# A decoder layer on one core: Silu from expert chunk 10, routing powers on Pool, and constant matmuls in idle steps

### What is the reference?

```python
x = x + attn(layernorm(x), sink_bias, Wq, bq, ...)        # 8 heads, window 32
x = x + xattn(layernorm(x), ctx, ctx, Wq, Wk, Wv, Wo)      # 16 heads of 8, 512 keys
# experts: flat = layernorm(x), 512 tokens; E = 8, I = 256, two chosen of a token
scores = softmax(flat @ router_weight.T + router_bias)
topk_w, topk_idx = top_k(scores, 2)
gu = einsum('th,ehn->ten', flat, gate_up_proj) + gate_up_bias
gate = minimum(gu[..., :I], 7); up = clip(gu[..., I:], -7, 7)
act = (up + 1) * gate * sigmoid(1.702 * gate)
down = einsum('tei,eih->teh', act, down_proj) + down_bias
x = x + (down[chosen] * topk_w).sum()
```

### What does the change do?

Silu takes over at chunk 10 instead of 20, with its table loaded there; DVE's closing product of chunks 10 to 19 goes, and Pool's product takes Silu's result in its place. DVE makes the product of chunks 18, 19 and 20. The exponentials of the second batch's routing become powers of e on Pool (2 x 8 columns), which take their place in Pool's stream ahead of its next own product, and the selection of batch 1 moves behind chunk 20. TensorE gets nine multiplications of constants: five around the last windowed outputs, and two in each of steps 8 and 9, the last four behind a wait for the first residual.

```diff
@@ -46,7 +46,9 @@
 FFN_FROM = STEPS
 EPS = 1e-5
 GATE = 1.702
-SILU_FROM = 20
+SILU_FROM = 10
+BASE = float(np.exp(1.0))
+SHARED = (18, 19, 20)
 ONES2 = float(np.uint32(0x3F803F80).view(np.float32))
 MASKED = -1e30
 PAIRS1 = H1 // 2
@@ -94,6 +96,7 @@
         mv = sb("mv", [P, 3, NT, 2])
         veps = sb("veps", [P, 3, NT])
         mhalf = sb("mhalf", [P, 2])
+        base = sb("base", [P, 2, NE])
         rstd = sb("rstd", [P, 3, NT])
         xn = sb("xn", [P, 3, NT, D])
         xnT1 = sb("xnT1", [P, B, SPAN])
@@ -321,14 +324,26 @@
                 pool.wait_ge(act_ready, n - 1)
             nc.gpsimd.tensor_tensor(gu3[:, n % 2, :], g1[:, n % 2, :], u3[:, n % 2, :], ALU.mult).then_inc(gu3_ready, 1)
 
+        def silu_times_up(pool, n):
+
+            m, c = n // NC, n % NC
+            pool.wait_ge(u3_ready, n + 1)
+            pool.wait_ge(th_ready, n + 1)
+            if n - 1 in SHARED:
+                pool.wait_ge(silu_act_ready, n - SILU_FROM)
+            if c == 0:
+                pool.wait_ge(dn_ps, m - AHEAD + 1)
+            nc.gpsimd.tensor_tensor(act_sb[:, m % AHEAD, c, :], th[:, n % 2, :], u3[:, n % 2, :], ALU.mult).then_inc(silu_act_ready, 1)
+
         @block.gpsimd
         def _(pool):
             nc.gpsimd.memset(mhalf[:, :], -0.5).then_inc(half_ready, 1)
+            nc.gpsimd.memset(base[:, :, :], BASE).then_inc(half_ready, 1)
             nc.gpsimd.memset(kparts[:, TERMS:SLOTS, :].rearrange("p a b -> p (a b)").bitcast(fp32), ONES2).then_inc(ones_ready, 1)
             nc.gpsimd.memset(qparts[:, TERMS:SLOTS, :].rearrange("p a b -> p (a b)").bitcast(fp32), 0.0).then_inc(ones_ready, 1)
             nc.gpsimd.memset(nmq[:, :, :, :, :, :].rearrange("p a b c d e -> p (a b c d e)").bitcast(fp32), 0.0).then_inc(ones_ready, 1)
             nc.gpsimd.memset(vaug[:, NKT:, :, :], 0.0).then_inc(vaug_clear, 1)
-            pool.wait_ge(half_ready, 1)
+            pool.wait_ge(half_ready, 2)
             for b in range(B):
 
                 pool.wait_ge(var_ready, b + 1)
@@ -365,19 +380,18 @@
                         split_max(pool, u)
                 if k == 3:
                     split_max(pool, UNITS - 1)
-                    for chunk in range(Y2_CHUNK):
+                    for chunk in range(SILU_FROM):
                         gate_times_up(pool, chunk)
+                    for chunk in range(SILU_FROM, Y2_CHUNK):
+                        silu_times_up(pool, chunk)
                 pool.wait_ge(var_ready, B + 1 + k)
                 nc.gpsimd.tensor_tensor(rstd[:, n, 2 * b:2 * b + 2], veps[:, n, 2 * b:2 * b + 2], mhalf[:, 0:2], ALU.pow).then_inc(rstd_ready, 1)
-            for n in range(Y2_CHUNK, SILU_FROM):
-                gate_times_up(pool, n)
-            for n in range(SILU_FROM, NX * NC):
-                m, c = n // NC, n % NC
-                pool.wait_ge(u3_ready, n + 1)
-                pool.wait_ge(th_ready, n + 1)
-                if c == 0:
-                    pool.wait_ge(dn_ps, m - AHEAD + 1)
-                nc.gpsimd.tensor_tensor(act_sb[:, m % AHEAD, c, :], th[:, n % 2, :], u3[:, n % 2, :], ALU.mult).then_inc(silu_act_ready, 1)
+            for n in range(Y2_CHUNK, NX * NC):
+                if n == ROUTER_CHUNK - 1:
+                    pool.wait_ge(lg_ready, B)
+                    nc.gpsimd.tensor_tensor(ex[:, 2:4, :], base[:, :, :], lg[:, 2:4, :], ALU.pow).then_inc(ex_ready, 1)
+                if n not in SHARED:
+                    silu_times_up(pool, n)
 
 
         @block.scalar
@@ -446,7 +460,7 @@
                 if kind == "cwT":
                     act.wait_ge(m7_full, k + 1)
                     nc.scalar.activation(cwT[:, cols], ps[0:NE, M7, 0:S], ACT.Copy).then_inc(m7_read, 1)
-                if kind == "router":
+                if kind == "router" and b == 0:
                     act.wait_ge(lg_ready, b + 1)
                     nc.scalar.activation(ex[:, 2 * b:2 * b + 2, :], lg[:, 2 * b:2 * b + 2, :], ACT.Exp).then_inc(ex_ready, 1)
 
@@ -518,6 +532,9 @@
                 if n >= 2:
                     act.wait_ge(u3_ready, n - 1)
                 nc.scalar.activation(u1[:, n % 2, :], ps[:, 2 + n % 2, 0:S], ACT.Identity, bias=bias_u).then_inc(u1_ready, 1)
+                if n == SILU_FROM:
+                    act.wait_ge(half_ready, 1)
+                    nc.scalar.activation(warm[:, :], mhalf[:, 0:1], ACT.Silu)
 
             for g in range(LAST + 1):
                 for kind, k in uses_at(g):
@@ -536,9 +553,6 @@
                 if n in LATE:
                     single(*LATE[n])
                 expert_half(n)
-                if n == SILU_FROM:
-                    act.wait_ge(half_ready, 1)
-                    nc.scalar.activation(warm[:, :], mhalf[:, 0:1], ACT.Silu)
             half_tanh(NX * NC - 1)
 
 
@@ -722,10 +736,12 @@
                 nc.vector.tensor_tensor(cw[:, tt, :], hw[:, 0, tt, :], hw[:, 1, tt, :], ALU.add).then_inc(cw_ready, 1)
                 dve.wait_ge(cw_ready, b + 1)
 
-                halves = SILU_FROM // NC - NE if b else NE
-                if b:
-                    nc.vector.tensor_scalar(cwh[:, tt, halves:], cw[:, tt, halves:], 1.0 / GATE, None, ALU.mult)
-                link(nc.vector.tensor_scalar(cwh[:, tt, 0:halves], cw[:, tt, 0:halves], 0.5, None, ALU.mult))
+                halves = min(max(SILU_FROM // NC - NE * b, 0), NE)
+                if halves < NE:
+                    last = nc.vector.tensor_scalar(cwh[:, tt, halves:], cw[:, tt, halves:], 1.0 / GATE, None, ALU.mult)
+                if halves > 0:
+                    last = nc.vector.tensor_scalar(cwh[:, tt, 0:halves], cw[:, tt, 0:halves], 0.5, None, ALU.mult)
+                link(last)
 
             single("q2", 0)
             turn_p(3)
@@ -753,11 +769,22 @@
                 nc.vector.tensor_scalar(u3[:, n % 2, :], u1[:, n % 2, :], -6.0, 8.0, ALU.max, ALU.min).then_inc(u3_ready, 1)
                 if 1 <= n <= SILU_FROM:
                     activate(n - 1)
+                if n - 1 in SHARED:
+                    silu_times_up(n - 1)
 
             def expert_chunk(n):
                 expert_half(n)
                 if n in COMBINES:
                     combine(COMBINES[n])
+
+            def silu_times_up(n):
+
+                m, c = n // NC, n % NC
+                dve.wait_ge(th_ready, n + 1)
+                dve.wait_ge(silu_act_ready, n - SILU_FROM)
+                if c == 0:
+                    dve.wait_ge(dn_ps, m - AHEAD + 1)
+                nc.vector.tensor_tensor(act_sb[:, m % AHEAD, c, :], th[:, n % 2, :], u3[:, n % 2, :], ALU.mult).then_inc(silu_act_ready, 1)
 
             def activate(n):
 
@@ -814,7 +841,7 @@
                 expert_chunk(n)
                 if n == Y2_CHUNK:
                     normalise(2, x2, tiles_of(1), 6)
-                if n == ROUTER_CHUNK:
+                if n == ROUTER_CHUNK + 1:
                     top_two(1)
             for m in range(12, NX):
                 combine(m)
@@ -1000,7 +1027,10 @@
             single("xn2", 0)
             single("q2", 0)
             outputs1(2)
+            pe.wait_ge(m7_read, use["q2", 0] + 1)
+            keep_clock(M7, 2)
             outputs1(3)
+            keep_clock(M7, 3)
 
             def row_waits(g):
 
@@ -1125,6 +1155,10 @@
                 scores(g)
                 if 2 <= g < LAG2:
                     keep_clock(5, 5 if X1_STEP < g <= X1_STEP + 2 else 2)
+                if g == LAG2:
+                    pe.wait_ge(x1_ready, B)
+                if LAG2 <= g < LAG2 + LAGV:
+                    keep_clock(6, 2)
                 if LAG2 + LAGV <= g < STEPS + LAG2 + LAGV:
                     weighted_values(g - LAG2 - LAGV)
                 for kind, k in uses_at(g):
```

### What does the profiler show before the change?

How to read it: one execution, slowest core, us unless ns; L and a number is a source line. 1 busy time by engine, 2 the same in 40 slices (tenths; PEclk the granted TensorE clock), 3 DMA queues, 4 the chain that set the end, 5 groups by cost and what they waited for, 6 DMA issues and landing times.

```text
span 143.7 us, 3204 instructions
## 1 busy us (share of the span) xinstructions
PE 124.3 (87%) x1133; PEld 76.3 (53%) x1134; DVE 115.2 (80%) x290; ACT 81.6 (57%) x180; POOL 43.4 (30%) x85
## 2 busy tenths in 40 slices
PE   5899888468957995997999899999899899699991
PEld 2256666333222342443453454555687698489991
DVE  6467797879997796997999688564889997997873
ACT  3035713930146785996979598784544657556530
POOL 8351002027240202022021224432443662454640
PEclk9999999999996899999999999999999999999999
DMA  4999508654770024020000000000000000010001
GB/s 112 358 325 367 163 7 157 137 85 66 138 146 18 0 45 71 12 35 9 0 5 11 0 0 5 5 0 0 5 0 0 5 0 0 0 37 0 2 5 37
DMA packets 8256, 8.49 MB, mean 59 GB/s; under 512 B 809, under 2 KB 6321, under 8 KB 8241
## 3 DMA queue, kind: packets, MB, share of 16 engines
q1 hardware_dynamic: 7952, 7.47, 21.6%
q10 hardware_dynamic: 288, 0.82, 1.9%
HBM read 4.75 MB, written 0.26 MB: 35 GB/s over the span
## 4 chain that ended last, share of the span: by engine, by line
PE 51%; DVE 22%; DMA 11%; ACT 6%; issue 6%; POOL 1%; SPq 0%; DVEq 0%; ACTq 0%; POOLq 0%
PE ps L1065 9%; PE ps L1080 9%; PE ps L1083 8%; DMA qst<-nmp 7%; PE ps L1104 6%; DVE m L788 5%; PE ps L1038 4%; PE ps L1022 4%; DVE xbo L780 3%; ACT pT L482 3%; DMA xs<-x 3%; DMA qst<-qparts 2%; DVE stats L559 2%; PE ps L884 1%; DVE xn L571 1%
## 5 line engine op out<-in xcount | busy, mean ns | idle before, releaser
L788 DVE TENSOR_REDUCE m<-ps 128x2 f32<-128x1024 f32 x32 | 38.1, 1219 | 4.0 <-PE ps L1022 3.7
L482 ACT ACTIVATE pT<-ps 128x512 f32<-128x512 f32 x64 | 34.5, 590 | 9.9 <-PE ps L1038 9.7
L1022 PE MATMUL ps<-kst,qst 64*128 64x512 bf16 x64 | 18.6, 391 | 5.1 <-DMA qst<-nmp 3.1
L322 POOL TENSOR_TENSOR big<-big 128x256 f32<-128x256 f32 x20 | 15.6, 780 | 21.4 <-DVE big L753 21.4
L1080 PE MATMUL ps<-xnT,wexp 128*128 128x256 f32 x64 | 20.2, 397 | 1.8 <-DVE big L750 1.8
L520 ACT ACTIVATE big<-ps,bup 128x256 f32<-128x256 f32 x32 | 15.0, 469 | 11.2 <-PE ps L1083 10.9
L1065 PE MATMUL ps<-pT,vaug 128*32 128x256 f32 x256 | 21.3, 406 | 0.0
L1038 PE MATMUL ps<-qst,kst 64*128 64x256 bf16 x128 | 19.2, 278 | 0.3 <-ACT pT L482 0.2
L1083 PE MATMUL ps<-xnT,wexp 128*128 128x256 f32 x64 | 19.0, 379 | 0.0
L750 DVE TENSOR_SCALAR big<-ps,w 128x256 f32<-128x256 f32 x32 | 15.3, 477 | 2.7 <-PE ps L1080 2.2
L1104 PEld LDWEIGHTS ps<-wexp,big 128*128 128x128 f32 x128 | 15.9, 192 | 1.1 <-issue 0.6
(11 more groups left out here) (135 smaller groups left out, 166.0 us busy)
## 6 DMA issues: line engine op xcount, KB each, us to landing
wexp<-gu SPq DMA_DIRECT2D x1, 2048.0 KB, 11.6
kst<-kparts SPq DMA_DIRECT2D x16, 128.0 KB, 3.2
qst<-qparts SPq DMA_DIRECT2D x16, 64.0 KB, 2.5
ctx_sb<-ctxT ACTq DMA_DIRECT2D x1, 512.0 KB, 5.0
w<-pack SPq DMA_DIRECT2D x1, 412.0 KB, 5.5
w<-pack ACTq DMA_DIRECT2D x1, 290.0 KB, 3.7
xs<-x SPq DMA_DIRECT2D x2, 128.0 KB, 4.6
out<-xbo SPq DMA_DIRECT2D x2, 128.0 KB, 1.8
```

The lines of the kernel that those rows point to most:

```text
L322: nc.gpsimd.tensor_tensor(gu3[:, n % 2, :], g1[:, n % 2, :], u3[:, n % 2, :], ALU.mult).then_inc(gu3_ready, 1)
L482: nc.scalar.activation(pT2[:, g % RING, 1 - k:4:2, :], psb(4 + k).rearrange("p (j q) -> p j q", j=2), ACT.Exp, scale=float(HD2) ** -0.5).t ...
L788: nc.vector.tensor_reduce(m2[:, qt, 2 * pair:2 * pair + 2], ps[:, s2_bank(g):s2_bank(g) + 2, :], AX.X, ALU.max, negate=True).then_inc(m2_r ...
L1022: last = mm(psb(s2_bank(g) + s), qst[half, pair, b, qt * P:(qt + 1) * P], kst[half, pair, b * SK:(b + 1) * SK], start=True, stop=True)
```

### What were the times without the change?

| | |
|---|---|
| time, median of 3 runs | 144.89 us (143.81 to 145.54) |
| the profiled execution | 145.51 us, span 143.7 us |
| TensorE matmul busy | 124.3 us, 87% |
| DVE busy | 115.2 us, 80% |
| ScalarE busy | 81.6 us, 57% |
| Pool busy | 43.4 us, 30% |
| chain that ended last | PE 51%, DVE 22%, DMA 11%, ACT 6%, issue 6%, Pool 1% |

### Faster or slower?

New time over old: 0.9912, so faster.

The changed kernel takes 143.7 us (median of 13) against 144.94 us for the kernel before (median of 13 beside it): ratio 0.9912, 95% interval 0.9882 to 0.9941, so about 1.3 us, or 0.9%, faster: a small gain, but the interval excludes a ratio of 1. The execution profiled took 144.38 us, with a span of 142.6 us.

The account below looks back on a forecast made before the run. It took TensorE to bound both stretches: attention's chain of waits goes through it, and it is busy 14.4 of 15 us in the experts. From 144.89 us, gains of 1.1 and 0.3 us gave 143.5 us, range 142.3 to 145.2.

Parts of the forecast that it names:

- TensorE's clock in attention: Attention, 40 to 48 us: the granted clock of 0.79 rises; about 1.1 of its 1.3 us reaches the end.
- What the fall costs: Attention, 40 to 48 us: two weighted-value sets lose 2 x 0.44 us, other matmuls 0.4 us, some 1.3 us.
- Two chances in three that the fall goes: Attention, 40 to 48 us: chance that the added constants remove the clock dip; where it stays, 0.3 us gained.
- the constants cost nothing of their own: Attention and before: constant matmuls fall where TensorE waits for DVE or a transfer, so their own time costs nothing.
- The experts, 0.3 us gained: Experts: savings on DVE and ScalarE, less the table load's delay, put at 0.3 us gained.
- The load of Silu's table: Ahead of the second output projection: the 1.28 us load precedes the copy leading to it, about 0.5 us late.
- Everything else in the experts: Experts: DVE loses near 3 us of work, but with TensorE busy 14.4 of 15 us under 1 us returns.
- The selection one chunk later: Experts, batch 1: TensorE's 1.36 us wait is not removed; the next chunk's gate sum waits instead.
- The way to a slower time: Experts: Pool's power grows with columns to 4 to 5.5 us, selection 1 to 2 us late; slower 0.08.

### Why was the prediction right?

The forecast was 143.5 us, a gain of 1.4 us: 1.1 us from TensorE's clock in attention and 0.3 us from the experts. The kernel came out at 143.7 us. The time was right and so was its main cause; the small term came out near nothing, as forecast, only because two errors in it cancel, and that was luck.

**The cause of the gain is TensorE's clock.** In the kernel before, the granted clock was 0.79 in the mean from 40 to 48 us, and eight matmuls of the attention weights by the values took 1.08 us instead of 0.64. With the nine constant multiplications it was 1.00, and the matmuls took 0.64 us. Added to the kernel before and nothing else, the nine constants brought 143.25 us, ratio 0.9876 (0.9826 to 0.9925), the whole gain and perhaps more. All the other changes without the constants brought 144.65 us, ratio 0.9968 (0.9925 to 1.0011), which can't be told from none. Nor do constants that leave a fall standing bring a gain that can be told from none: with four of the nine the changed kernel took 145.01 us (0.9923 to 1.0026), with the other five 145.33 us (0.9994 to 1.0135).

**What the fall costs** was put at some 1.3 us, of which 1.1 us would reach the end. In the traces the query product behind the slow stretch starts 1.07 us earlier (47.74 to 46.67 us), and that difference is there again at 97 us (1.07 us, by the weighted values that start at 97.44 before and 96.37 after). That the two are equal is partly chance: in between the difference is up to 1.67 us, since TensorE's waits for the transfers of maxima differ (1.49 and 0.91 us at one of them, 0.91 and 1.39 us at the next). Inside the slow stretch, from the first set of weighted values to the query product, 2.99 us became 1.93; the two sets make up 0.88 us of that 1.06, as forecast. The rest is 0.18 us where 0.4 us was put for score and query matmuls: the query matmuls took 0.72 us before and 0.70 us after, so they hardly ran slow. Executions of the kernel before agree: of those that the ratio compares, the ones in which the clock fell have a median of 145.1 us, the four in which it held 143.9 us, 1.2 us apart. The step held in kind and about in size: TensorE is on the chain that sets the end, so what its clock loses there isn't made up.

**Two chances in three that the fall goes** were given, and it went: the mean clock was 0.998 or more in 11 of 13 executions. But the forecast reckoned with one place to fall at, 40 to 48 us, and there are two. The timeline of TensorE before the fall, in the kernel before, shows only short waits:

```profile
40.63 0.39 PE L1022 MATMUL ps<-kst,qst 64*128 64x512 bf16 x1 [0.73 <-DMA qst<-nmp]
...
42.00 0.37 PE L1022 MATMUL ps<-kst,qst 64*128 64x512 bf16 x1 [0.69 <-DVE m L788]
...
43.85 0.28 PE L973 MATMUL ps<-msk,nmq 128*32 128x128 bf16 x2 [0.81 <-ACT xnT L440]
```

None is over 0.81 us, but they follow one another, and the engine is busy 0.69 of 2 us from 40 to 42 us. Filling just these steps, with four constants, moved the fall to 33 us (clock 0.63 from 32 to 36 us) and left the time at 145.01 us. Filling just the stretch at 28 to 31 us, with five, left the fall at 44 to 48 us (clock 0.58) and the time at 145.33 us. So the kernel has two stretches behind which the clock can fall. It need not: in the trace of the kernel before, TensorE is busy 2.13 of 4 us from 28 to 32 us and the clock held behind that, while with the four constants it was busy 2.17 of these 4 us and the clock fell. Why one execution falls there and another doesn't wasn't tested.

The Trainium skill, on the page "TensorE: Matmul & The Clock Gate", section "HAM oscillation — how this bites in real kernels", tells of a clock that drops behind a long wait for a transfer, so that the matmuls behind it start at the lower level. The traces agree that it drops behind waits, with 0.57 to 0.63 as means of the 4 us around a fall; but here many short waits went ahead of it, not one long one.

**That the constants cost nothing of their own,** since they fall into waits of TensorE, held, nearly. The turning of the normalised second input behind two of them started at 43.13 instead of 42.60 us, but its copy stood behind exponentials on ScalarE in any case and moved only from 43.41 to 43.55 us.

**The experts, 0.3 us gained,** is a term that came out small, as forecast, but as the difference of two larger ones that were both put too low. From the copy of the last head outputs to the last burst of down products the traces show 36.34 us in the kernel before and in the one with the constants alone, 36.26 to 36.27 us in the changed kernel and in the three with its experts and fewer constants, and 34.97 us where the table load was moved once more. So:

- The load of Silu's table, moved ahead of ScalarE's copy of o2T (the turned attention outputs of batch 1, which the second output projection multiplies), was said to make that copy about 0.5 us late. It cost 1.30 us: put into the 1.20 us for which ScalarE waits for the up sum of chunk 10, it let the projection start without a wait of TensorE, and the kernel took 142.44 us, ratio 0.9823 (0.9754 to 0.9892). The 0.5 us fit the timeline of before, where TensorE's turning of o2T starts 0.91 us behind the start of the up part's bias on ScalarE (104.52 and 103.61 us), so that much of the load would have been over when the copy was due. In the changed kernel that distance is 0.11 us, and the copy waits for nearly the whole load.
- Everything else in the experts was said to bring under 1 us, as TensorE is busy 14.4 of 15 us there. It brought 1.37 us, 0.57 us of it behind the second output projection, where DVE's busy time from 104.5 to 119.5 us fell by 1.59 us in the changed kernel; which of the changes there brought it no run shows. The other 0.80 us lie ahead of the turning of o2T, in a stretch that the prediction leaves out: from the copy of the last head outputs to the turning are 3.92 us before and 3.12 after. There DVE's product of chunk 8, a chunk that the change leaves as it was, started at the same time as a Pool product and took 1.00 us; in the changed kernel it starts 0.22 us ahead of Pool's and takes 0.42 us. These are the rows of DVE and Pool, first of the kernel before:

```profile
102.14 0.30 DVE L753 TENSOR_SCALAR big<-big 128x256 f32<-128x256 f32 x1 [0.45 <-ACT big L520]
102.58 1.00 DVE L769 SCALAR_TENSOR_TENSOR big<-big 128x256 f32<-128x256 f32 x1
...
102.57 0.72 POOL L322 TENSOR_TENSOR big<-big 128x256 f32<-128x256 f32 x1 [0.85 <-DVE big L753]
```

and then of the changed kernel:

```profile
101.07 0.29 DVE L769 TENSOR_SCALAR big<-big 128x256 f32<-128x256 f32 x1 [0.46 <-ACT big L534]
101.28 0.42 DVE L796 SCALAR_TENSOR_TENSOR big<-big 128x256 f32<-128x256 f32 x1
...
101.50 0.79 POOL L325 TENSOR_TENSOR big<-big 128x256 f32<-128x256 f32 x1 [0.85 <-DVE big L769]
```

  Before, the product starts 0.44 us behind the clamp ahead of it and not 0.21 us, though neither the tanh nor the Pool product that it reads was late. That 0.23 us and the 0.58 us of the longer product make up about the 0.80 us. What held its start isn't shown, so this part of the gain was not foreseen and its cause stays open. The kernel with the constants alone has the slow product (1.00 us) too, so it goes with the experts' changes and not with the clock.
- The selection one chunk later was said to move TensorE's wait and not to end it. That was so: 1.36 us for the gate sum before, 0.87 us for the routing weights and 0.26 us for the gate sum after, 1.13 us in all.

So 1.37 us less 1.30 us: 0.07 us gained in the traces, one of each kernel, where 0.3 us was forecast.

**The way to a slower time,** a power on Pool that grows with its columns and so holds up the selection of experts, was real in part: sixteen columns took 2.90 us against 0.70 us for two, less than the 4 to 5.5 us feared. It ended 0.65 us before the selection read it, and the selection stands one chunk later than before. With the selection a chunk earlier it might have been waited for; this wasn't tried.

### What carries over to other kernels?

Read the granted clock by stretch before counting busy shares: where the clock falls on the chain that sets the end, the loss can reach the time nearly whole (here 1.07 us in the stretch, 1.2 us between executions), and multiplications of constants in idle steps can buy it back. Fill every thin stretch, not just the one behind which the fall shows in one trace, since another execution can fall behind another. When a fixed cost such as a table load is moved, put it into a wait of its own engine, and take the neighbours' times from the schedule as it will be with the other changes, not as it was.

### What did the runs show of the hardware?

- The clock can fall without any long wait: the last three waits ahead of the fall were 0.73, 0.69 and 0.81 us, and nine matmuls of 512 columns (a pair is busy 0.60 us) in two places were enough to hold it in 11 of 13 executions, against 4 of 19 without them.
- The table load took 1.28 us; it started 0.02 us behind the end of ScalarE's instruction ahead of it, and the next started 0.02 us behind the load's end. The Trainium skill, "ScalarE: Activation LUTs", section "What ACT_TABLE_LOAD costs", gives about 1283 ns for the load, with which this agrees, and about 1380 ns more to drain, of which these traces show nothing.
- A power on Pool took 0.70 us for two columns and 2.90 us for sixteen, by estimate about 0.16 us a column beyond two ((2.90 - 0.70) / 14), while a product of 256 columns took 0.73 us.
- DVE's product of two tiles (128x256) took 1.00 us when a Pool product of 0.72 us started 0.01 us ahead of it, and 0.42 us when it started first. Pool's own product took 0.79 us when DVE's started ahead of it. The Trainium skill, "SBUF — State Buffer", section "Who interferes with whom", says that a DVE instruction with two inputs in SBUF contends with a Pool instruction that reads SBUF, and that the order of issue decides which of them blocks. The rows agree in the order; they don't show the port.
